# Memory attention: the high parts cast on ScalarE, the subtraction moved ahead in VectorE's order, sums with one tensor operand, the mask written in order

## The diff under test

ScalarE makes the two high parts (f32 to bf16 copies of 128x1464) at the start of its step, ahead of the next row's mask; VectorE no longer makes them. VectorE's two subtractions stand directly after the sums, before turn 0 and the maximum. The sums and the maximum use `tensor_scalar` with a per-partition scalar operand in place of `tensor_tensor`, and the maximum is one instruction shorter. The mask's bias is written with contiguous addresses and its flags are read with a step of 11 bytes; before, the flags were read contiguously and the bias written with a step of 120 elements.

```diff
-nc.scalar.activation(mask_bias[p % 2][:, 0:body].rearrange("o (t p) -> o p t", p=TILE),
-                     flags[:, 0:body].rearrange("o (p t) -> o p t", p=TILE), ACT.Identity,
+nc.scalar.activation(mask_bias[p % 2][:, 0:body].rearrange("o (t p) -> o t p", p=TILE),
+                     flags[:, 0:body].rearrange("o (p t) -> o t p", p=TILE), ACT.Identity,
                      bias=hidden_bias[:, 0:1], scale=-HIDDEN)
...
+                def high_part(b, p, j, k):                          # ScalarE
+                    if k == 0:
+                        act.wait_ge(copied_dve, DVE_TURNS * (b + 1))
+                        act.wait_ge(copied_act, ACT_TURNS * (b + 1))
+                        after(act, parts_out[p % 2], 16 * WRITES * (2 * j + p // 2))
+                    nc.scalar.activation(columns(parts[p % 2][:, 0, k, :, :]), columns(keys_t[p % 2][:, k, :, :]),
+                                         ACT.Copy).then_inc(hi_ready, 1)
...
                 def step(b, p, j):                                  # ScalarE
+                    high_part(b, p, j, 0)
+                    high_part(b, p, j, 1)
                     if ahead:
                         hide(b + 1, following, turn_of)
...
                 def rest_part(b, p, k):                             # VectorE
                     dve.wait_ge(hi_ready, KD * b + k + 1)
+                    if k == 0:
+                        dve.wait_ge(copied_dve, DVE_TURNS * (b + 1))
...
-chain(nc.vector.tensor_tensor(out=row_max[:, :], in0=part_max[:, 0:1], in1=part_max[:, 1:2], op=ALU.max))
-nc.vector.tensor_scalar(neg_max[:, :], row_max[:, :], -SCALE, None, ALU.mult).then_inc(max_ready, 1)
+nc.vector.tensor_scalar(neg_max[:, :], part_max[:, 0:1], part_max[:, 1:2], -SCALE, ALU.max,
+                        ALU.mult).then_inc(max_ready, 1)
...
-nc.vector.tensor_scalar(any_key[:, :], row_max[:, :], HIDDEN / 2, None, ALU.is_gt)
-chain(nc.vector.tensor_tensor(out=inv_sum[:, :], in0=part_sum[:, 0:1], in1=part_sum[:, 1:2], op=ALU.add))
+nc.vector.tensor_scalar(any_key[:, :], neg_max[:, :], -SCALE * HIDDEN / 2, None, ALU.is_lt)
+chain(nc.vector.tensor_scalar(inv_sum[:, :], part_sum[:, 0:1], part_sum[:, 1:2], None, ALU.add))
 chain(nc.vector.reciprocal(inv_sum[:, :], inv_sum[:, :]))
-nc.vector.tensor_tensor(out=factor[:, :], in0=inv_sum[:, :], in1=any_key[:, :],
-                        op=ALU.mult).then_inc(factor_ready, 1)
+nc.vector.tensor_scalar(factor[:, :], inv_sum[:, :], any_key[:, 0:1], None,
+                        ALU.mult).then_inc(factor_ready, 1)
...
                         sums(b - 1)                                 # VectorE, step
+                    rest_part(b, p, 0)
+                    rest_part(b, p, 1)
                     if ahead:
                         turn_copy(b + 1, following, 0)
                     maximum(b)
-                    high_part(b, p, j, 0)
-                    high_part(b, p, j, 1)
                     if ahead:
                         turn_copy(b + 1, following, 2)
                     if not number(b) or b >= 2:
                         scale_rows(b - 2)
-                    rest_part(b, p, 0)
                     if ahead:
                         turn_copy(b + 1, following, 4)
-                    if ahead:
                         turn_copy(b + 1, following, 6)
-                    rest_part(b, p, 1)
```

More of the change, by code:

```diff
@@ L1792, in memory_attention_pass @@
         part_max = mem.sbuf("part_max", [SEQ, 2])
-        row_max = mem.sbuf("row_max", [SEQ, 1])
         neg_max = mem.sbuf("neg_max", [SEQ, 1])
@@ L1934, in first_mask @@
                     body = (TILES - 1) * TILE
-                    nc.gpsimd.tensor_scalar(mask_bias[0][:, 0:body].rearrange("o (t p) -> o p t", p=TILE),
-                                            flags[:, 0:body].rearrange("o (p t) -> o p t", p=TILE), -HIDDEN, HIDDEN,
+                    nc.gpsimd.tensor_scalar(mask_bias[0][:, 0:body].rearrange("o (t p) -> o t p", p=TILE),
+                                            flags[:, 0:body].rearrange("o (p t) -> o t p", p=TILE), -HIDDEN, HIDDEN,
                                             ALU.mult, ALU.add)
@@ L2175, in turn_copy, with rest_part @@
                     last.then_inc(copied_dve, 1)
-                def high_part(b, p, j, k):
+                def rest_part(b, p, k):
+                    dve.wait_ge(hi_ready, KD * b + k + 1)
                     if k == 0:
                         dve.wait_ge(copied_dve, DVE_TURNS * (b + 1))
[L2181 to L2188, removed]
                     after(dve, low_ready, KD * rows_before(b, 1) + k + 1 if not number(b) or b >= 1 else 0)
@@ L2235, in scale_rows @@
                                             ALU.subtract, ALU.mult).then_inc(x_new, 1)
-                LINKS = {"residual": 1, "sums": 2, "maximum": 2}
+                LINKS = {"residual": 1, "sums": 2, "maximum": 1}
                 def step(b, p, j):
```

## What the kernel has to compute

```python
scale = 1.0 / jnp.sqrt(D)                                    # D = 256, one head
scores = jnp.einsum('bsd,bmd->bsm', x, ctx) * scale          # 32 x 100 x 1444
scores = jnp.where(memory_mask[:, None, :], scores, -1e30)
attn = jax.nn.softmax(scores, axis=-1)
readout = jnp.einsum('bsm,bmd->bsd', attn, ctx)
out = jnp.where(jnp.any(memory_mask, axis=-1)[:, None, None], readout, 0)
x = _layernorm(x + out)
```

## The kernel as it stood

| what | value |
|---|---|
| time, median of 3 runs | 3128.25 us (3125.58 to 3128.8) |
| the profiled execution: its time, its span | 3129.93 us, 3128.0 us |
| busy over the span: PE, DVE, ACT, POOL | 94%, 72%, 55%, 48% |
| busy from 600 to 700 us (in the memory pass): PE, DVE, ACT, POOL | 93.07, 91.39, 63.18, 82.39 us |
| the same stretch: granted clock, busy share of the DMA engines | 1.00, 0.86 |
| VectorE's subtraction (L2190), mean of one; two in each row | 1953 ns |
| TensorE's score matmuls and turn 0 end, after the start of a row's scores (655.10 to 661.74 us) | 6.64 us |

### Its profile

One profiled execution on the slowest core, in us unless ns is written; L12 is line 12 of the kernel. 1 busy time (PEld: TensorE's weight loads), 2 busy tenths in 40 slices (PEclk: granted clock), 3 DMA queues, 4 the chain that ended last, 5 costly groups with the idle time before them and its releaser, 6 DMA issues. The chain is left out here.

```text
span 3128.0 us, 100463 instructions
## 1 busy us (share of the span) xinstructions
PE 2937.5 (94%) x35392; PEld 2057.5 (66%) x35392; DVE 2267.4 (72%) x3920; ACT 1718.4 (55%) x3314; POOL 1501.8 (48%) x2417
## 2 busy tenths in 40 slices
PE   7999899999979999997999889999999999998898
PEld 5777455555545565565777667777777777776455
DVE  4666599999975545554455479999998998996566
ACT  3555466666621111111455458888888888887443
POOL 3555587878740000000444445555555555554565
PEclk9999799999989999998899889999999999999999
DMA  5000288888870000004200047887888888884110
GB/s 135 1 0 1 72 211 222 217 223 218 222 220 7 14 14 14 8 7 102 56 0 0 2 110 185 190 193 186 191 191 189 191 190 190 189 192 117 39 44 31
DMA packets 207447, 358.61 MB, mean 115 GB/s; under 512 B 36508, under 2 KB 162636, under 8 KB 199644
## 3 DMA queue, kind: packets, MB, share of 16 engines
q1 hardware_dynamic: 206028, 355.90, 47.5%
q10 hardware_dynamic: 1296, 1.12, 0.1%
HBM read 264.72 MB, written 85.07 MB: 112 GB/s over the span
## 5 line engine op out<-in xcount | busy, mean ns | idle before, releaser
L2833 DVE TENSOR_REDUCE cross_part_max<-cross_max_ps 100x2 f32<-100x960 f32 (+1 forms) x768 | 854.7, 1155 | 89.1 <-PE cross_max_ps L2738 47.7
L2650 ACT ACTIVATE cross_probs<-cross_prob_ps 124x400 f32<-124x400 f32 x1536 | 731.8, 503 | 175.5 <-PE cross_prob_ps L2750 124.2
L2750 PE MATMUL cross_prob_ps<-cross_query_op,cross_key_op 108*128 108x100 bf16 x6144 | 525.4, 209 | 7.2 <-issue 3.3
L2750 PEld LDWEIGHTS cross_prob_ps<-cross_query_op,cross_key_op 108*128 108x128 bf16 x6144 | 363.8, 97 | 206.0 <-ACT cross_probs L2650 69.5
L2734 PE MATMUL cross_max_ps<-cross_key_op,cross_query_op 96*100 96x480 bf16 (+1 forms) x1536 | 461.1, 374 | 2.2 <-DVE cross_part_max L2833 2.2
L2768 PE MATMUL cross_out_ps<-cross_probs,cross_values 120*32 120x100 f32 x12288 | 344.1, 252 | 0.0
L1072 ACT ACTIVATE moe_tanh_g<-moe_gate_ps 128x512 f32<-128x512 f32 (+1 forms) x112 | 61.8, 552 | 464.9 <-PE moe_up_ps L1125 462.0
L2768 PEld LDWEIGHTS cross_out_ps<-cross_probs,cross_values 120*32 120x32 f32 x12288 | 259.4, 110 | 30.9
L787 DVE TENSOR_REDUCE attn_row_max<-attn_score_ps 100x8 f32<-100x800 f32 x128 | 127.1, 993 | 205.4 <-PE attn_score_ps L627 202.0
L1059 POOL TENSOR_TENSOR moe_rstd<-moe_var_eps,shared_minus_half 128x4 f32<-128x4 f32 x7 | 7.1, 1010 | 536.8 <-DVE moe_var_eps L1277 536.8
L1952 POOL TENSOR_TENSOR memory_parts<-memory_rest,memory_parts 128x1464 bf16<-128x1464 f32 x63 | 227.9, 3618 | 4.9
(11 more groups left out here) (259 smaller groups left out, 6137.1 us busy)
## 6 DMA issues: line engine op xcount, KB each, us to landing
cross_key_op<-key_parts SPq DMA_DIRECT2D x384, 183.0 KB, 2.8
key_parts<-memory_parts SPq DMA_DIRECT2D x567, 122.0 KB
cross_key_op<-key_parts SPq DMA_DIRECT2D x384, 122.0 KB, 2.7
memory_keys<-in_ctx SPq DMA_DIRECT2D x32, 1320.0 KB
cross_keys<-in_ctx SPq DMA_DIRECT2D x32, 1320.0 KB
cross_key_op<-key_parts SPq DMA_DIRECT2D x384, 61.0 KB, 3.4
memory_keys<-in_ctx SPq DMA_DIRECT2D x32, 124.0 KB
cross_keys<-in_ctx SPq DMA_DIRECT2D x32, 124.0 KB
```

Source lines behind the costliest of these rows:

```text
L2650: nc.scalar.activation(probs[:, c, i, :], prob_ps[0:LAST, i % 2, 0:FOUR_Q], ACT.Exp, scale=SCALE).then_inc(probs_ready, 1)
L2750: last = nc.tensor.matmul(prob_ps[0:FULL, i % 2, n * SEQ:(n + 1) * SEQ], key_op[g][:, c, i, n * TILE:n * TILE + FULL], query_op[:, FOUR * ...
L2833: nc.vector.tensor_reduce(part_max[:, h:h + 2, c], max_ps[0:SEQ, 2 * pair:2 * pair + 2, 0:chunk_width(c)], AX.X, ALU.max).then_inc(max_tak ...
```

## Forecast, written ahead of the run

TensorE was taken to set the pace in the memory pass: two vanished waits, 1.38 us in each of 31 rows, give 43 us, less 1 to 3 us given back, making about 3087 us, range 3076 to 3112.

## Measured

Change in run time: -1.6%.

| | before | after |
|---|---|---|
| time, median of 4 runs each | 3128.53 us (3125.58 to 3128.81) | 3077.58 us (3073.33 to 3081.13) |
| ratio of after to before, 95% interval | | 0.9839 (0.9822 to 0.9856) |
| span of the profiled execution | 3128.0 us | 3074.3 us |
| memory pass, from its first to the next pass's first GpSimd instruction | 330.44 to 913.81: 583.37 us | 331.81 to 863.62: 531.81 us |
| mean of 31 rows, start of scores to start of scores | (881.49 - 338.09) / 31 = 17.53 us | (837.28 - 338.81) / 31 = 16.08 us |

The account below looks back on a forecast made before the run.

Parts of the forecast that it names:

- TensorE sets the pace, and its waits for the copies of turns 2 and 4 vanish: Memory pass: TensorE takes 17.49 us a row; its only matmul waits, 0.96 and 0.42 us for VectorE's copies, disappear.
- Both waits together are 1.38 us a row: Memory pass: removing TensorE's two waits for VectorE's copies saves 1.38 us in each of 31 rows, 43 us.
- 1 to 3 us may be given back in new small waits: Memory pass: new small waits may take back 1 to 3 us of the 43 us saved.
- the forecast of 16.1 us for a row: Memory pass: a row takes 16.1 us after the change, with the kernel at about 3087 us.
- The DMA engines at 0.93 could hold back part of it: DMA engines, busy 0.86 at 17.49 us a row, would stand at 0.93 and could hold back part of the gain.
- The subtraction between turns 2 and 4 makes copies late, and goes where TensorE makes scores: VectorE's subtraction delays copies; both subtractions move into TensorE's 6.64 us of scores, at about 2.4 and 4 us.
- One-operand sums take about 0.15 us: VectorE's single-element tensor_tensor instructions, one of 2.35 us read as waiting for GpSimd, take some 0.15 us with one operand.
- ScalarE can pay, if the mask gets short; 1.5 to 3 us expected: ScalarE affords two casts of 1.5 us each if the mask, 5997 ns, shrinks to 1.5 to 3 us.
- The fear that reading in steps of 11 bytes costs more than the scattered writes: ScalarE's mask takes say 8 us, delaying the copy of turn 1 by about 3 us; some 3175 us; slower 0.06.
- the mask left at 6 us: Case where ScalarE's mask stays unchanged at 6 us: the kernel takes about 3122 us.
- The last row's parts leave earlier: End of the memory pass: the last row's parts leave earlier, with no size given.
- the sum's 41: Whole kernel: 43 us from vanished waits, with 1 to 3 us perhaps given back, making about 3087 us.

## Review

### Why the prediction was right in its sum, and where it was not

The main cause of the 51 us: VectorE's copies of TensorE's turns 2 and 4 came late, because two casts (1.96 us a row) and a late maximum stood ahead of them, and TensorE stood still for the copies. The change gave the casts to ScalarE. With casts and subtractions put back on VectorE at their old places the kernel took 3105.63 us, with the subtractions alone put back 3072.78: the casts are worth 33 us. What was left of the change in the first of these two runs, the short sums with the shorter maximum and the mask's order, is worth another 18 (3124.02 to 3105.63). No run has one of these alone with the casts on VectorE. The trace speaks for the maximum: the casts behind it start 8.99 us into the row there and 9.85 before, while the copies of turns 0 and 1 start some 6.7 and 8.1 us into it in both.

Point by point:

- *TensorE sets the pace, and its waits for the copies of turns 2 and 4 vanish.* Right. The usual row went from 17.49 to 15.54 us, and the matmuls of turns 4 and 6 have no idle time before them any more.
- *Both waits together are 1.38 us a row.* This is the term that was mis-sized: the row lost 1.95 us. The waits were read from the matmuls' brackets (0.96 and 0.42 us), whose ends are modelled; the weight loads of the same two turns stood idle for 1.39 and 0.84 us. By the starts in the row, turn 4 came 1.13 us earlier in the kernel after and turn 6 1.83. A row's length, or the start of the same turn in two rows, prices a wait; a bracket does not.
- *1 to 3 us may be given back in new small waits.* This was too small by far: 16.7 us were (31 rows of 15.54 us would be 481.7, they took 498.5). The cause is late writes: a cast waits for the writes of two rows before, the subtractions for the cast, and the copies of the turns for the subtractions; 4.2 us of it are subtractions that met GpSimd's work. The two errors cancelled, and the forecast of 16.1 us for a row met 16.08 by luck.
- *The DMA engines at 0.93 could hold back part of it.* The share came out as said (0.93), and so did a loss, but it was for the most part not theirs. With 720 KB of 1320 fewer in each row's large load the share fell to 0.72, the casts' waits for the writes fell from 35.0 to 20.8 us (from 420 to 820 us), and the time stayed at 3076.83 us. With the same bytes and the loads issued by ScalarE and no longer by SyncE, it fell to 3063.33 and no cast waited for a write. So the limit is SyncE's program: 18 writes take it 13.04 us of a row of 15.64, and the loads and their wait for the attention product stand between them in order. Whether the time to issue the loads or that wait counts more was not separated.
- *The subtraction between turns 2 and 4 makes copies late, and goes where TensorE makes scores.* It passed the casts' delay on, but its own place did not matter. With both put back at their old places, the casts on ScalarE, the kernel was as fast (3072.78 us, an interval that overlaps). Once the copy of turn 2 is on time, the first of them ends as TensorE ends turn 4. At their new place they stand ahead of the copy of turn 0, and so a late cast delays TensorE: that is how the late writes came to cost most of their time (from the third row on the rows lost 16.8 us against rows of 15.54, and 6.4 with the subtractions put back).
- *One-operand sums take about 0.15 us.* Right in kind: 0.20 to 0.21 us, where they had taken 1.5 and 2.4. Their main worth was missed, though: it lies in the maximum, where a two-operand instruction on one element of each partition, put back together with the sums, took 2.14 to 2.47 us in seven early rows and the kernel 3084.95.
- *ScalarE can pay, if the mask gets short; 1.5 to 3 us expected.* Right: 1.96 us, and casts of 1.42 each against an estimate of 1.5. The fear that reading in steps of 11 bytes costs more than the scattered writes did not come true. For the mask left at 6 us the prediction had some 3122 us, which was 25 us too much: with its old order put back alone the kernel took 3096.75, as rows whose cast starts at once still take 15.54 us.
- *The last row's parts leave earlier.* It was named without a size; from the start of the last row's scores to the next pass it was 6.0 us less (32.3 to 26.3), the largest part of the 10 us by which the measured gain of 51 us passed the sum's 41. With the subtractions put back this stretch takes 29.3 us, with casts and subtractions 31.7, and with the mask's order or the sums put back 26.3 and 26.4: here the subtractions' new place is worth some 3 us and the casts' some 2.4.

### What to carry to other kernels

When an engine is the pace-maker and shows small idle times in its brackets, look at what the engine that releases it did just before, and move that work, not the copy; then price the gain by starts of the same instruction, not by the brackets. Before a shorter period is written down, add up each engine's program for one period, the queue that only issues DMAs included: here SyncE waited for parts 2.3 us at a time in a row of 17.47 us, which leaves some 0.4 us in a row of 15.54 (an estimate), and in the kernel after it never waited for them. Work that depends on a DMA having landed should not stand in program order ahead of a copy that the pace-maker needs.

### What the runs showed of the hardware that was not expected

- Scattered writes cost ScalarE and GpSimd alike: the mask of 1320 elements on one partition took 6.0 us on ScalarE with bf16 written in steps of 240 bytes, and 1.96 with bytes read in steps of 11; on GpSimd, once in each kernel, 5.91 and 1.83.
- A wait for GpSimd can move to another instruction. The 100x256 scaling on VectorE took 0.40 us before and 2.14 in the mean after; in the row shown it starts at 653.61 and ends at 656.16 us, GpSimd's making of a part runs from 653.03 to 656.01. It costs little: in that row turn 4 ends at 655.64 and its copy, behind the scaling, starts at 656.08; the weight load of turn 6 waits 0.24 us for it, and the row takes 15.64 us in place of 15.54. It reads one tile of this size and not two, and no run shows why it waits all the same.
- The engine that issues DMAs can hold a kernel back where the DMA engines do not: with fewer bytes the time stayed at 3076.83 us, with the loads issued by ScalarE it fell to 3063.33. The Trainium skill ("DMA: Bandwidth & Descriptors", section "Issuing engines are not separate DMA queues") says that starting DMAs from several engines only saves the sequencer's time to start them, which is usually small beside the DMA itself. Here this time is not small: 18 writes of 122 KB take SyncE 13.04 us of a 15.64 us row, 0.72 us each, while 122 KB take some 0.5 us at the 238 GB/s of the stretch from 500 to 800 us (an estimate). How much of the 14 us that moving three loads a row away brought is such time, and how much the wait for the attention product that then no longer stands among the writes, no run here separates.
